# Attention: value products alternate between two column groups of TensorE, and the shift in large units is divided between VectorE and GpSimd

**Profile.** The page is one execution under the profiler, slowest core; times in us unless marked ns, Lnnn a source line. Parts: engine busy times, 40 slices in busy tenths (PEclk is TensorE's granted clock), DMA queues, the critical chain, the costliest instruction groups (busy, mean ns, idle before and its releaser), DMA issues.

```text
span 795.6 us, 14603 instructions
## 1 busy us (share of the span) xinstructions
PE 702.0 (88%) x4876; PEld 588.5 (74%) x4876; DVE 600.9 (76%) x1515; ACT 486.5 (61%) x1132; POOL 400.5 (50%) x618
## 2 busy tenths in 40 slices
PE   4889999957769999999999999999995888999996
PEld 4689999954456677666767766676774758999996
DVE  5846675635969999999999999999996775666751
ACT  2235565521477888787887878888885134556551
POOL 1543224325536667676666766666761045432342
PEclk9989999986959999999999999999999769999999
DMA  9967648950000000000000000000000024875411
GB/s 206 349 196 220 196 139 248 253 143 9 0 1 2 1 1 1 2 1 1 1 1 2 2 1 2 1 1 1 2 1 1 27 73 153 241 207 165 142 18 14
DMA packets 47088, 60.17 MB, mean 76 GB/s; under 512 B 6351, under 2 KB 41377, under 8 KB 47008
## 3 DMA queue, kind: packets, MB, share of 16 engines
q1 hardware_dynamic: 38576, 51.01, 20.6%
q0 software_dynamic: 8448, 8.35, 5.8%
HBM read 44.67 MB, written 17.90 MB: 79 GB/s over the span
## 4 chain that ended last, share of the span: by engine, by line
PE 57%; DVE 14%; ACT 13%; issue 10%; POOL 3%; DMA 3%; POOLq 0%; SPq 0%; DVEq 0%; ACTq 0%
PE ps L997 9%; ACT exps_ L714 8%; PE ps L958 7%; DVE nmax L1255 6%; PE ps L875 5%; PE ps L876 5%; PE ps L877 5%; PE ps L972 5%; PE ps L859 4%; PE ps L858 4%; PE ps L857 4%; POOL dispatched L500 3%; DVE exps_ L1275 2%; ACT weightsT L728 2%; PE ps L810 1%
## 5 line engine op out<-in xcount | busy, mean ns | idle before, releaser
L714 ACT ACTIVATE exps_<-ps,nmax 128x1024 f32<-128x1024 f32 (+7 forms) x256 | 191.0, 746 | 46.9 <-DVE nmax L1255 46.7
L1255 DVE TENSOR_REDUCE nmax<-ps 128x1 f32<-128x1024 f32 (+7 forms) x256 | 190.7, 745 | 32.3 <-PE ps L959 32.3
L573 POOL TENSOR_SCALAR exps_<-exps_,zlam,zrec 128x1024 f32<-128x1024 f32 (+7 forms) x128 | 121.2, 947 | 114.9 <-DVE zrec L1261 113.2
L958 PE MATMUL ps<-kst,qst 128*128 128x512 f32 (+3 forms) x384 | 131.3, 407 | 24.1 <-ACT exps_ L714 23.2
L997 PE MATMUL ps<-weightsT,vst 128*32 128x128 f32 x1152 | 149.2, 275 | 0.3 <-ACT weightsT L728 0.3
L997 PEld LDWEIGHTS ps<-weightsT,vst 128*32 128x32 f32 x1152 | 115.2, 109 | 20.2 <-issue 11.0
L1179 DVE SCALAR_TENSOR_TENSOR hlo<-ps,hhi 128x320 fp32r<-128x320 f32 x128 | 62.8, 492 | 76.3 <-ACT hhi L640 76.2
L875 PE MATMUL ps<-w2hi,hhi 128*128 128x256 f32 x384 | 109.2, 284 | 0.9 <-ACT ysb L648 0.9
L876 PE MATMUL ps<-w2lo,hhi 128*128 128x256 f32 x384 | 107.7, 281 | 0.0
L877 PE MATMUL ps<-w2hi,hlo 128*128 128x256 f32 x384 | 107.7, 280 | 0.0
L972 PE MATMUL ps<-const,exps_ 128*128 128x128 f32 x576 | 98.1, 280 | 6.7 <-DVE exps_ L1275 6.7
(11 more groups left out here) (145 smaller groups left out, 1347.5 us busy)
## 6 DMA issues: line engine op xcount, KB each, us to landing
w1raw<-in_L_ffn_w SPq DMA_DIRECT2D x16, 1024.0 KB, 5.3
w2raw<-in_L_ffn_w SPq DMA_DIRECT2D x16, 1024.0 KB, 9.0
dispatched<-zeros SPq DMA_DIRECT2D x2, 2580.0 KB, 19.6
dsp<-dispatched SPq DMA_DIRECT2D x14, 258.0 KB, 5.1
dsp<-dispatched SPq DMA_DIRECT2D x14, 129.0 KB, 5.2
x<-in_L_attn_x SPq DMA_DIRECT2D x2, 512.0 KB, 5.2
x<-residual SPq DMA_DIRECT2D x8, 128.0 KB, 2.4
out<-x SPq DMA_DIRECT2D x2, 512.0 KB, 3.9
```

The lines of the kernel that those rows point to most:

```text
L573: pool.tensor_scalar(e1, e1, zlam[:, b:b + 1], zrec[:, b, 1:2], ALU.mult, ALU.mult).then_inc(s_scaled, 1)
L714: act.activation(ex[u % UB][s][:, 0:n], score_region(u, s)[:, 0:n], ACT.Exp, bias=nmax[:, u % UB, s:s + 1], scale=1.0, accum_out=zsum[:, u ...
L958: pe.matmul(o[:, a:b], q, keys, start=True, stop=(b < n))
L1255: dve.tensor_reduce(nmax[:, u % UB, s:s + 1], score_region(u, s)[:, 0:n], AX_X, ALU.max, negate=True).then_inc(s_nm, 1)
```

**Timings so far.**

| | before |
|---|---|
| median of 3 runs | 800.96 us |
| the profiled execution, its own time | 797.4 us |
| its span in the profile | 795.6 us |
| TensorE matmul busy | 702.0 us (88%) |
| VectorE busy | 600.9 us (76%) |
| ScalarE busy | 486.5 us (61%) |
| GpSimd busy | 400.5 us (50%) |
| busy in the 100 us from 400 (attention alone) | TensorE 92.74, VectorE 92.21, ScalarE 81.15, GpSimd 69.19 |
| row maxima by VectorE in those 100 us (16 a head) | 69 |

**Reference program.**

```python
energy = jnp.einsum('bqhad,bkhad->bahqk', qd, kd)
energy = jnp.where(causal, NEG, energy)
scores = softmax(energy / np.sqrt(D))                    # D = 16, two softmaxes per head (a = 0, 1)
diff = scores[:, 0] - lam * scores[:, 1]
diff = softmax(jnp.where(causal, NEG, diff))             # a third softmax
att = jnp.einsum('bhqv,bvhd->bqhd', diff, v)
att = att * rsqrt(jnp.mean(att * att, axis=-1, keepdims=True) + EPS) * rms_w
att = att * (1.0 - LAM_INIT)
return att.reshape(b, s, E) @ Wo
```

**Modification.** The products of a unit alternate between two groups of 32 columns of TensorE: even key blocks are summed in one stretch of PSUM partitions, odd key blocks in the next. Bank 7 now holds one head and four parts of it; ScalarE copies the bank to `parts`, four matmuls against a constant of ones (`C_SUM`) add the two parts of each tile and turn them back to rows, and ScalarE copies the sum to `att`. GpSimd squares a head's rows while the next one is worked on. The transposes, squares and reductions per head pair after the last head are gone. ScalarE's copy of the head stands at the beginning of its step 2, not at its end. The shift of tiles 7, 6, 5 and 4 is divided: VectorE does the first 5, 4, 4 and 4 blocks of 128 keys, GpSimd the last 3, 3, 2 and 1.

```diff
--- before.py
+++ after.py
...
+POOL_BLOCKS = {7: 3, 6: 3, 5: 2, 4: 1}
...
+def chunk_plan():
+
+    at, first, queries, sums = Q0CH, {}, {}, {}
+    for h in range(H):
+        for u, t in enumerate(TILES):
+            first[h, u] = at
+            at += (t + 4) // 4
+            if u in Q_AFTER and h < H - 1:
+                queries[h, Q_AFTER.index(u)] = at
+                at += 1
+            if u == SUM_AFTER and h > 0:
+                sums[h - 1] = at
+                at += 1
+    sums[H - 1] = at
+    return first, queries, sums
+
+
+SUM_AFTER = 3
 Q0CH = 2
+FIRST, QUERIES, SUMS = chunk_plan()
...
+    c[i, C_SUM + VP * (i // (2 * VP)) + i % VP] = 1.0
...
-            attT = normed[:, 0:H // 2 * 4 * P].rearrange("p (i j n) -> p i j n", i=H // 2, j=4)
-
-            an = xn.rearrange("p t (h d) -> p t h d", h=H)
-            asq = spare.rearrange("p (i n) -> p i n", i=H // 2)
+            att = normed[:, 0:H * NT * VP].rearrange("p (h j g v) -> p h j g v", h=H, j=4, g=2)
+            parts = sba("parts", [P, 4 * P])
+
+            an = spare[:, 0:NT * D].rearrange("p (t h d) -> p t h d", t=NT, h=H)
+            asq = qtok[:, :, :, 0, :, :]
...
+                def shift_rest(h, u):
+
+                    b, t = u % UB, TILES[u]
+                    rest = ex[b][0][:, (t + 1 - POOL_BLOCKS[t]) * P:(t + 1) * P]
+                    pool.wait_ge(s_dmax, 8 * h + u + 1)
+                    pool.tensor_scalar(rest, rest, dmax[:, b:b + 1], zrec[:, b, 0:1], ALU.subtract, ALU.mult).then_inc(s_dif2, 1)
+
                 def head(h, hh, last):
                     for u in range(8):
                         scale(h, u)
+                        if u % 2 == 1:
+                            shift_rest(h, u - 1)
...
+                    if h > 0:
+
+                        pool.wait_ge(s_pt, 2 + SUMS[h - 1] + 1)
+                        a = att[:, h - 1, :, :, :].rearrange("p j g v -> p (j g) v")
+                        pool.tensor_tensor(asq[:, :, h - 1, :, :].rearrange("p k r d -> p k (r d)"), a, a, ALU.mult).then_inc(s_asq, 1)
...
                 def copy_head(h, hh):

                     act.wait_ge(s_pv, 2 + 8 * h + 8)
-                    rows = slice(64 * hh, 64 * hh + 64)
-                    act.activation(attT[rows, bass.ds((h - hh) // 2, 1), :, :].rearrange("p o t q -> p (o t q)"), pbank(7)[rows, :], ACT.Copy).then_inc(s_attev, 1)
+                    act.activation(parts[:, :], pbank(7), ACT.Copy).then_inc(s_attev, 1)
+
+                def copy_sum(h):
+
+                    i = SUMS[h]
+                    act.wait_ge(s_t, i + 1)
+                    bank = pbank(5 + i % 2)[:, 0:NT * VP]
+                    act.activation(att[:, h, :, :, :].rearrange("p j g v -> p (j g v)"), bank, ACT.Copy).then_inc(s_pt, 1)
+                    if h == H - 1:
+                        act.activation(asq[:, :, h, :, :].rearrange("p k r d -> p k (r d)"), bank.rearrange("p (k v) -> p k v", k=NT), ACT.Square).then_inc(s_asql, 1)

                 def head(h, hh, first, last):
                     for u in range(10 if last else 8):
+                        if u == 2 and not first:
+                            copy_head(h - 1, 1 - hh)
                         if u < 8 and (v := unit_at(h, hh, u, 1, first, last)):
                             exps(v[0], v[2], 1, v[3])
                         if v := unit_at(h, hh, u, -2, first, last):
...
                             exps(v[0], v[2], 0, v[3])
                         if v := unit_at(h, hh, u, -2, first, last):
                             next_queries(*v)
-                        if u == 2 and not first:
-                            copy_head(h - 1, 1 - hh)
+                            if v[2] == SUM_AFTER and v[0] > 0:
+                                copy_sum(v[0] - 1)
...
-                for i in range(H // 2):
-                    act.wait_ge(s_att, i + 1)
-                    act.activation(asq[:, i, :], pbank(i), ACT.Square).then_inc(s_asq, 1)
+                copy_sum(H - 1)
...
+                        if c == 1:
+                            pe.wait_ge(s_dif2, 4 * h + u // 2 + 1)
...
+                def sum_parts(h):
+
+                    i = SUMS[h]
+                    pe.wait_ge(s_attev, 1 + h + 1)
+                    pe.wait_ge(s_pt, i + 1)
+                    for j in range(4):
+                        mm = pe.matmul(pbank(5 + i % 2)[:, 2 * VP * j:2 * VP * (j + 1)], parts[:, j * P:(j + 1) * P], const[:, C_SUM:C_SUM + 2 * VP], start=True, stop=True)
+                    mm.then_inc(s_t, 1)

                 def values(h, hh, u, last):

                     t = TILES[u]

-                    pe.wait_ge(s_pt, 2 + Q0CH + chunks_before(h, u, last) + chunks_of(u))
+                    pe.wait_ge(s_pt, 2 + FIRST[h, u] + chunks_of(u))
                     if u == 0:

                         pe.wait_ge(s_attev, h + 1)
                         pe.wait_ge(s_vstage, h + 1)
-                    row = VP * (2 * hh + t // 4)
-                    o = ps[row:row + VP, 7, (t % 4) * P:(t % 4 + 1) * P]
                     for kb in range(t + 1):
-                        mm = pe.matmul(o, vst[hh][:, kb, :], pT[u % 2][:, kb * P:(kb + 1) * P], start=(kb == 0), stop=(kb == t))
+                        row = VP * (2 * (t // 4) + kb % 2)
+                        o = ps[row:row + VP, 7, (t % 4) * P:(t % 4 + 1) * P]
+                        mm = pe.matmul(o, vst[hh][:, kb, :], pT[u % 2][:, kb * P:(kb + 1) * P], start=(kb < 2), stop=(kb > t - 2))
                     mm.then_inc(s_pv, 1)
...
                             next_queries(v[0], v[2], v[3])
+                            if v[2] == SUM_AFTER and v[0] > 0:
+                                sum_parts(v[0] - 1)
...
-                pe.wait_ge(s_attev, 2 + H)
-                for i in range(H // 2):
-                    for j in range(4):
-                        mm = pe.transpose(pbank(i)[:, j * P:(j + 1) * P], attT[:, i, j, :], ident)
-                    mm.then_inc(s_att, 1)
+                sum_parts(H - 1)
...
                 def shift(h, u):

-                    b, n = u % UB, (TILES[u] + 1) * P
+                    b, n = u % UB, (TILES[u] + 1 - POOL_BLOCKS.get(TILES[u], 0)) * P
                     e0 = ex[b][0][:, 0:n]
                     dve.wait_ge(s_dmax, 8 * h + u + 1)
                     dve.tensor_scalar(e0, e0, dmax[:, b:b + 1], zrec[:, b, 0:1], ALU.subtract, ALU.mult).then_inc(s_dif, 1)
...
+                dve.wait_ge(s_kcs, 2 * KVH)
+                dve.memset(ps[VP:2 * VP, 7, 0:P], 0.0).then_inc(s_attev, 1)
...
-                for i in range(H // 2):
-                    dve.wait_ge(s_asq, i + 1)
-                    ins = dve.tensor_reduce(ams[:, i * 2 * NT:(i + 1) * 2 * NT], asq[:, i, :].rearrange("p (k v) -> p k v", v=VP)[:, :, 0:HD], AX_X, ALU.add)
-                link(ins)
+                am = ams[:, :].rearrange("p (k h) -> p k h", k=NT)
+                dve.wait_ge(s_asq, H - 1)
+                dve.tensor_reduce(am[:, :, 0:H - 1], asq[:, :, 0:H - 1, 0, :], AX_X, ALU.add)
+                dve.wait_ge(s_asql, 1)
+                link(dve.tensor_reduce(am[:, :, H - 1], asq[:, :, H - 1, 0, :], AX_X, ALU.add))
                 link(dve.tensor_scalar(ams[:, :], ams[:, :], 1.0 / HD, None, ALU.mult))
-                w2 = asq[:, :, :].rearrange("p i (k v) -> p (i k) v", v=VP)[:, :, HD]
-                dve.scalar_tensor_tensor(ams[:, :], w2, RMS_EPS, ams[:, :], ALU.mult, ALU.add).then_inc(s_ams, 1)
+                dve.scalar_tensor_tensor(am, asq[:, :, :, 1, 0], RMS_EPS, am, ALU.mult, ALU.add).then_inc(s_ams, 1)
                 dve.wait_ge(s_asd, 1)
                 link(dve.reciprocal(ars[:, :], asd[:, :]))
                 newton(ars[:, :], ams[:, :], anw[:, :])
-                vals = ps[:, :, :].rearrange("p i (j e g v) -> p i j e g v", j=4, e=2, g=2)
-                rec = ars[:, :].rearrange("p (i j e g) -> p i j e g", i=H // 2, j=4, e=2)
+                rec = ars[:, :].rearrange("p (k h) -> p k h", k=NT)
+
+                dve.wait_ge(s_pt, 2 + SUMS[H - 1] + 1)
                 for t in range(NT):
                     g, j = t // 4, t % 4
-                    ins = dve.tensor_tensor(an[:, t, :, :].rearrange("p (i e) d -> p i e d", e=2), vals[:, :, j, :, g, 0:HD],
-                                            rec[:, :, j, :, g][:, :, :, None].to_broadcast([P, H // 2, 2, HD]), ALU.mult)
+                    ins = dve.tensor_tensor(an[:, t, :, :], att[:, :, j, g, 0:HD], rec[:, 2 * j + g, :][:, :, None].to_broadcast([P, H, HD]), ALU.mult)
                 ins.then_inc(s_an, 1)
```

More of the change, by code:

```diff
@@ L66 @@
 C_IOTA = C_NOWHERE + 4
-C_ROPE = C_IOTA + CAP
+C_SUM = C_IOTA + CAP
+C_ROPE = C_SUM + 2 * VP
 C_END = C_ROPE + NT * 4 * 2 * HD
@@ L124, in chunks_of, with first_chunk @@
     return (TILES[u] + 4) // 4
-def chunks_before(h, u, last):
-    return NCH * h + (FIRST_LAST if last else FIRST)[u] if u >= 0 else NCH * (h - 1) + FIRST[u + 8]
+def first_chunk(h, u):
+    return FIRST[h, u] if u >= 0 else FIRST[h - 1, u + 8]
```

(51 more changed lines are left out.)

**Effect.** Slower: a run takes 2.2% more time than it did.

The changed kernel is slower. It took 817.96 us (median of 4 runs, 817.4 to 819.01) against 800.21 us before, measured beside it (4 runs, 798.21 to 802.17; the 800.96 above is the median of three of them): a ratio of 1.0224, 95% interval 1.0194 to 1.0253. The profiled span went from 795.6 to 815.3 us.

The account below looks back on a forecast made before the run. The prediction took VectorE, with its waits for TensorE's scores, as the engine that matters in attention. It summed 801 - 17 - 2 + 3 - 3 = 782 us, then allowed for column groups not overlapping: 784 us, range 769 to 802.

Parts of the forecast that it names:

- added: the early copy, a copy of 256 columns and the summing products, +3 us: ScalarE's 256-column copy per head (0.4 us, ScalarE has room), the early copy of the head and the summing products: +3 us.
- Value products, -17 us: Attention: column groups side by side halve the value products, shortening VectorE's score waits; 1.1 us a head, -17 us.
- Shift, -2 us: Large units: dividing the shift takes 0.6 us a head off VectorE, nearly all lost to collisions with GpSimd; -2 us.
- Tail, -3 us: After the last head: 32 transposes (3.71 us), eight squares and reductions give way to one short sum; -3 us.
- The way to the other side: Column groups do not overlap; summing, copies and GpSimd-VectorE collisions add 0.5 us a head: 806 us; chance of slower 0.12.

**Why the prediction was wrong.**

The prediction said 784 us (769 to 802) and faster with a chance of 0.74; the kernel took 818 us.

**The main cause of the slowdown is where ScalarE's copy of the head stands.** PSUM bank 7 now holds one whole head, and the copy out of it was put at the beginning of ScalarE's step 2, ahead of exps that did not depend on it. In the profile it waits there 2.35 us a head for the last value products of the old head; VectorE and TensorE then wait for the exps behind it (1.52 and 1.15 us in the timeline). With that one call moved back to the end of the step the kernel took 803.6 us for 818.0, and a head 23.83 us for 24.75 (23.32 before the change). Twice more the same move gave the same: 821.7 to 805.7 us with the shift undivided, 816.9 to 800.8 us with the copy of the sum moved.

**The step that failed is the term "added: the early copy, a copy of 256 columns and the summing products, +3 us".** It gave the copy of 256 columns 0.4 us on an engine with room and the early copy no price of its own; both were counted as work and not as waits ahead of other work of the same engine. The early copy alone was worth +14 to +16 us. What was asked was how long ScalarE is busy; what mattered was what stands behind the copy while it waits. The summing too was larger than taken: with the sums of 15 heads left out a kernel with the late copy fell from 803.6 to 797.7 us, 0.52 us a head. Late copy and no sums together make 20 us (818.0 to 797.7), where the term had 3.

**Value products, -17 us: the mechanism was right, the gain did not reach the end.** That the two column groups run side by side is plain: 16 records take 1.07 us for 1.93. The Trainium skill ("TensorEngine Tiling (Array Packing)", Key Properties) says that tiles operate independently and can load weights and multiply in parallel; by that rule, the trace agrees. VectorE's waits for scores fell from 7.8 to 4.4 us in 100. But the term was sized by VectorE's waits before, as if only they could change. The first head, which has neither copy nor sum, shows what the shorter products can do: from its start to that of the next it took 23.15 us with undivided shift and column groups against 23.71 before, 0.6 us for the 1.1 that were counted (TensorE's granted clock was 0.50 and 0.58 from 235 to 240 us in these two, so the lower of its two levels, 1.2 GHz, held for most of that stretch, and the gain at full speed may be another). In the later heads even this was lost: with column groups, whole shifts and the late copy a head takes 24.05 us, more than the 23.32 before. Part of the loss is the sum. Another part is VectorE itself: its subtractions of 512 and 640 columns take 1,146 and 1,156 ns there for 792 and 820 before, 0.69 us a head. In its sum the prediction let such stretching bear on the shift alone.

**Shift, -2 us: near the size, partly by luck.** The term took nearly all of the saving to be lost as VectorE's and GpSimd's instructions lengthen each other. Undoing the division costs 3.7 us in the changed kernel and 2.1 us with the late copy. VectorE's 640-wide shift took 840 ns, more than the 799 of the whole one before. Put alone into the kernel before, however, the same division cost 11 us (810.6 us), mostly by the subtraction of 512 columns, 1,565 ns for 792, ahead of which VectorE was 0.04 us late and behind it 0.82. So the term depended on what stands around it, which the prediction did not see.

**Tail, -3 us: right.** From the last value products to the transposes for the output projection it took 9.2 us for 12.1.

**The way to the other side** was put as 806 us and rested on column groups that do not overlap. They do overlap; it was slower mainly for a reason that the prediction had not named, the place of the copy. Only the part that summing and collisions would add 0.5 us a head came near: the sums alone cost 0.52.

What is still open: with the head's copy late and the sum's copy later the kernel is level with before (800.8 us, ratio 1.000). With the sums left out a head takes 23.31 us, while head 0 takes 22.7. In the trace these 0.6 us are two instructions of VectorE of 512 columns each, a subtraction (1.02 us for 0.69) and a shift (0.95 for 0.70). The subtraction starts while GpSimd squares the earlier head's rows (0.61 us), which head 0 does not have. Whether moving the square would give them back was not run. A copy placed so that TensorE hardly waits for the bank (0.18 us for 0.98) did not shorten the head (23.88 us for 23.62): GpSimd's 384 columns then took 1.91 us for 1.65, and VectorE's next large subtraction started 0.2 us later in the head.

**What to carry to other kernels.**

An instruction that waits costs what stands behind it in its engine's order, not its own length: before a call is moved earlier, look when its input is ready and what of the engine's next work is ready sooner. When a resource that two stages alternated on is given to one (here a PSUM bank for each head in place of half a bank), every hand-over needs the copy between them, somebody may have to wait for it (2.35 us for ScalarE at one place, 0.98 us for TensorE at another), and its place in the order has to be found by timing. A part of an engine's work that is moved to GpSimd should be tried in the kernel as it will stand: the same division cost 11 us in one order of work and saved 2 to 4 in another. And when a head grows though no wait grows, compare the same instruction of VectorE between two heads or two kernels: here 0.3 to 0.8 us a head lay in single instructions that took longer.

**What the runs showed of the hardware.**

GpSimd's subtract-and-multiply took 1,646 ns for 384 columns and its multiply-and-multiply 662 ns for as many, both in place in SBUF with two per-partition scalars; the other sizes of the shift in the changed kernel are 1,220 ns for 256 columns and 1,050 for 128. That GpSimd needs this long cannot all be VectorE's shift, since in this stretch of the run with both copies moved VectorE does its shift before GpSimd starts and not again until its end, and it still takes 1.65 us:

```profile
430.96 0.54 DVE L1319 TENSOR_SCALAR exps_<-exps_,dmax,zrec 128x512 f32<-128x512 f32 x1
...
431.92 1.65 POOL L591 TENSOR_SCALAR exps_<-exps_,dmax,zrec 128x384 f32<-128x384 f32 x1
...
432.35 0.50 DVE L1311 CUSTOM_DVE_ANT_0 exps_<-exps_ 128x256 f32<-128x256 f32 x1
...
433.51 0.44 DVE L1319 TENSOR_SCALAR exps_<-exps_,dmax,zrec 128x256 f32<-128x256 f32 x1
```

Whether the operation is slow by itself, or by VectorE's subtraction (432.35 us) in the middle of it, was not tried.

A subtraction of VectorE can be stretched past that of twice its width (1,565 ns for 512 columns, 1,217 for 1,024) with no wait shown ahead of it: such time shows as busy, and only the comparison of sizes gives it away. It took 0.80 us where GpSimd's scaling of 1,024 columns ran beside it for 0.3 us, and 1.57 us where it ran beside it for 1.0 us.

The lower granted clock cost two heads very different amounts. TensorE's granted clock was 0.93 over one head of the run with only the sum's copy moved, and 0.93 over one head of the run with only the head's copy late. The first took 1.0 us more than its neighbours (25.57 for 24.54), the second 0.1 us (23.95 for 23.83). In the first it was 0.57 from 315 to 319 us, so mostly the level of 1.2 GHz; in the 2 us before that TensorE had been busy for 1.45.
